# Graph attention on one core: transposing the probabilities by DMA blocks and VectorE instead of TensorE

### What is the reference?

```python
q, k, v = (split_heads(x @ W + b) for W, b in ((Wq, bq), (Wk, bk), (Wv, bv)))
scores = einsum('bhqd,bhkd->bhqk', q, k) / sqrt(64) + beta * adj
scores = where(adj > 0, scores, -9e15)
probs = softmax(scores)
attn = einsum('bhqk,bhkd->bhqd', probs, v)
out = layernorm(x + merge_heads(attn))
```

### What was edited?

ScalarE takes q and k out of PSUM with scale and bias (before, VectorE did). The probabilities of a pair are moved by 16 DMAs, one for each 32x32 block position, from `probs` to the mirrored block of a new buffer `p_mixed`, both in SBUF; VectorE's transpose, which turns every 32x32 block in place, then gives `p_turned`. The rounded pieces and the remainders are taken from `p_turned`. The PSUM bank of the transposes becomes a second bank for the sums. The semaphore that freed the projection banks becomes three, since ScalarE now frees those of q and k and VectorE those of v. Both sums of a pair stand at the end of TensorE's stage, and the DMA issues are spread over the stages.

```diff
+        p_mixed = in_piece(0, 2048, 1024, F32, "p (h g n) -> p h g n", h=2, g=GB)
+        p_turned = in_piece(0, 3072, 1024, F32, "p (h g n) -> p h g n", h=2, g=GB)
-        pT_ps = bank("pT_ps")
-        attn_ps = bank("attn_ps")
+        attn_ps = [bank("attn_ps0"), bank("attn_ps1")]
...
# SyncE
+            def move_probs(i, hp):
+                wait_alone(sp, exp_ready, halves(i, hp, 1))
+                wait_alone(sp, p_is_turned, halves(i, hp, 0) - 1)
+                for a in range(4):
+                    for b in range(4):
+                        queries, keys = (slice(n * BLOCK, (n + 1) * BLOCK) for n in (a, b))
+                        sp.dma_start(p_mixed[keys, :, :, queries].rearrange("p h g n -> p (h g) n"),
+                                     probs[queries, :, :, keys].rearrange("p h g n -> p (h g) n"))\
+                          .then_inc(p_loaded, 16)
+            def stage(i, hp, first, last, far):
+                scored = stage_before(i, hp, 1, first)
+                if hp == PAIRS - 1 and not first:
+                    store_y(i.before())
+                if scored:
+                    move_probs(*scored)
+                if hp == 0 and not last:
+                    load_adj(i)
+                if hp == 4 and far and not last:
+                    load_next_x(i)
+                if hp == PAIRS - 1 and not last:
+                    load_y(i, first)
...
# GpSimd
                     summed = stage_before(i, hp, 2, first)
-                    if summed:
-                        add_to_y(*summed, 0)
+                    if 1 <= hp < 3:
+                        fill_y(i, range(2 * hp - 2, 2 * hp))
                     qk_rest(i, hp, 0)
                     qk_rest(i, hp, 1)
                     if summed:
-                        add_to_y(*summed, 1)
-                    if hp < 2:
-                        fill_y(i, range(2 * hp, 2 * hp + 2))
+                        for half in range(2):
+                            add_to_y(*summed, half)
...
# TensorE
+            def bank_free(i, k, first):
+                if k < BANKS and first:
+                    return
+                i, k = (i, k - BANKS) if k >= BANKS else (i.before(), k - BANKS + TILES)
+                for hp in range(PAIRS):
+                    if k in (Q_AT[hp], K_AT[hp]):
+                        pe.wait_ge(qk_free, qk_of(i, hp, k == K_AT[hp]))
+                for tile, at in V_AT.items():
+                    if k == at:
+                        pe.wait_ge(v_free, v_nth(i, tile))
...
-                if summed:
-                    transpose_probs(*summed, 0)
                 project(i, hp, 0, first)
-                if summed:
-                    attend(*summed, 0, spread=hp == 2 and not last)
-                    transpose_probs(*summed, 1)
                 if scored:
                     scores(*scored)
                 project(i, hp, 1, first)
                 if summed:
+                    attend(*summed, 0, spread=hp == 2 and not last)
                     attend(*summed, 1)
...
# ScalarE
             def qk_rounded(i, hp, is_k):
...
+                act.activation(qk32[:, is_k, :], ps_of(i, k)[:, :], ACT.Identity, bias=bias,
+                               scale=down).then_inc(qk_free, 1)
...
             def pT_hi_of(i, hp, half):
-                act.wait_ge(pT_ready, halves(i, hp, half))
-                act.activation(pT_hi[:, half, :, :], pT_ps[:, :].rearrange("p (g n) -> p g n", n=N),
-                               ACT.Copy, scale=P_SCALE).then_inc(pT_rounded, 1)
+                act.wait_ge(p_is_turned, halves(i, hp, half))
+                since(act, attn_ready, halves(i, hp, half) - 2)
+                act.activation(pT_hi[:, half, :, :], p_turned[:, half, :, :], ACT.Copy,
+                               scale=P_SCALE).then_inc(pT_rounded, 1)
...
# VectorE
-            def qk_out(i, hp, is_k):
...
+            def turn_probs(i, hp, half):
+                if half == 0:
+                    dve.wait_ge(p_loaded, i.count(PAIRS * 256, hp * 256 + 256))
+                since(dve, pT_split, halves(i, hp, half) - 2)
+                dve.transpose(p_turned[:, half, :, :].rearrange("p g n -> p (g n)"),
+                              p_mixed[:, half, :, :].rearrange("p g n -> p (g n)")).then_inc(p_is_turned, 1)
...
             def mask_scores(i, hp, half):
...
+                if half == 0:
+                    wait_alone(dve, p_loaded, i.count(PAIRS * 256, hp * 256))
...
             def stage(i, hp, first, last):
...
+                if summed:
+                    for half in range(2):
+                        turn_probs(*summed, half)
+                for tile in V_TILES[hp]:
+                    v_rest(i, tile)
...
-                qk_out(i, hp, 0)
+                if scored:
+                    mask_scores(*scored, 0)
+                    mask_scores(*scored, 1)
+                if hp == 2 and not first:
+                    y_stats(i.before(), 1)
+                    variances(i.before(), range(GB))
                 if summed:
                     attn_out(*summed, 0, spread=hp == 2 and not last)
-                if scored:
-                    mask_scores(*scored, 0)
-                if summed:
-                    pT_lo_of(*summed, 1)
-                if scored:
-                    mask_scores(*scored, 1)
-                qk_out(i, hp, 1)
-                if summed:
                     attn_out(*summed, 1)
```

More of the change, by code:

```diff
@@ L254, in resnorm_attention @@
         proj_ready = sem("proj_ready")
-        proj_free = sem("proj_free")
+        first_free = sem("first_free")
+        v_free = sem("v_free")
+        qk_free = sem("qk_free")
         v_hi_ready = sem("v_hi_ready")
@@ L261, in resnorm_attention @@
         exp_ready = sem("exp_ready")
-        pT_ready = sem("pT_ready")
+        p_loaded = sem("p_loaded")
+        p_is_turned = sem("p_is_turned")
         pT_rounded = sem("pT_rounded")
@@ L371, in load_y @@
                 sp.dma_start(y[1 - i.parity], x_g[i.next().index()]).then_inc(y_loaded, 16)
-            def group(i, first=False, last=False, far=True):
[L374 to L381, removed]
+            def move_probs(i, hp):
[19 more added lines that the diff above has]
+                    load_y(i, first)
+            def group(i, first=False, last=False, far=True):
+                for hp in range(PAIRS):
+                    stage(i, hp, first, last, far)
             for g in range(GB):
@@ L401, in _ @@
             group(END, last=True)
+            move_probs(END, PAIRS - 1)
             for part in range(2):
@@ L471, in project @@
                     pe.wait_ge(w_split, slot(W_K if is_k else W_Q, hp) + 1)
-                pe.wait_ge(proj_free, tiles(i, k, -BANKS))
+                bank_free(i, k, first)
                 hi_x, lo_x = (xT[i.parity][:, e, :, :] for e in range(2))
@@ L519, in transpose_x @@
                 done.then_inc(proj_ready, 1)
[L521 to L526, removed]
             def spread_x(i):
                 pe.wait_ge(x_step, i.count(X_STEPS, 7))
-                pe.matmul(attn_ps[:, ALL_AT:], ones_b[:, :], diag[:, 0, :], start=True, stop=True)\
+                pe.matmul(attn_ps[0][:, ALL_AT:], ones_b[:, :], diag[:, 0, :], start=True, stop=True)\
                   .then_inc(x_spread, 1)
@@ L535, in attend @@
                 pe.wait_ge(pT_split, halves(i, hp, half))
-                since(pe, attn_scaled, halves(i, hp, half) - 1)
+                since(pe, attn_scaled, halves(i, hp, half) - 2)
                 if hp % (PAIRS // 2) == 0 and half == 0:
-                    pe.wait_ge(proj_free, tiles(i, V_AT[(GB - 1, 2 * hp // PAIRS)]))
+                    pe.wait_ge(v_free, v_nth(i, (GB - 1, 2 * hp // PAIRS)))
                 if spread:
@@ L542, in attend @@
                 for g in range(GB):
-                    to = attn_ps[:, g * VS:g * VS + HD + 1]
+                    to = attn_ps[half][:, g * VS:g * VS + HD + 1]
                     p_hi, p_lo = pT_hi[:, half, g, :], pT_lo[:, half, g, :]
@@ L553, in stage @@
                     if first:
-                        pe.wait_ge(proj_free, FIRST_TILES)
+                        pe.wait_ge(first_free, FIRST_TILES)
                     else:
@@ L560, in stage @@
                     pe.wait_ge(w_step, OTHERS_SCALED - 3)
-                    pe.matmul(attn_ps[:, :2 * P], ones_b[:, :], diag[:, 0:2, :].rearrange("p a b -> p (a b)"),
+                    pe.matmul(attn_ps[0][:, :2 * P], ones_b[:, :], diag[:, 0:2, :].rearrange("p a b -> p (a b)"),
                               start=True, stop=True).then_inc(w_spread, 1)
-                if summed:
-                    transpose_probs(*summed, 0)
                 project(i, hp, 0, first)
-                if summed:
-                    attend(*summed, 0, spread=hp == 2 and not last)
-                    transpose_probs(*summed, 1)
                 if scored:
@@ L587, in _ @@
                 if n >= BANKS:
-                    pe.wait_ge(proj_free, n - BANKS + 1)
```

(79 more changed lines are left out.)

### Where does the old version spend its time?

One profiled execution on the slowest core, in us unless ns is written; L12 is line 12 of the kernel. 1 busy time (PEld: TensorE's weight loads), 2 busy tenths in 40 slices (PEclk: granted clock), 3 DMA queues, 4 the chain that ended last, 5 costly groups with the idle time before them and its releaser, 6 DMA issues.

```text
span 2794.7 us, 62634 instructions
## 1 busy us (share of the span) xinstructions
PE 2739.2 (98%) x22331; PEld 1571.5 (56%) x22331; DVE 2116.6 (76%) x6655; ACT 1274.9 (46%) x2869; POOL 985.1 (35%) x911
## 2 busy tenths in 40 slices
PE   5999999999999999999999999999999999999997
PEld 2555555555555555555555555555555555555554
DVE  7777777777777777777777777777777777777765
ACT  2544444444444444444444444444444444444434
POOL 1333333333333333333333333333333333333332
PEclk7999999999999999999999999999999999999998
DMA  6211222202222112222022221122221122220211
GB/s 182 49 32 43 73 73 73 56 24 67 73 73 73 37 37 72 73 73 69 25 54 73 73 73 44 30 73 72 73 69 32 46 73 73 73 47 27 73 47 46
DMA packets 444930, 170.83 MB, mean 61 GB/s; under 512 B 384928, under 2 KB 410528, under 8 KB 444640
## 3 DMA queue, kind: packets, MB, share of 16 engines
q1 hardware_dynamic: 444464, 166.48, 23.8%
q0 software_dynamic: 176, 0.40, 0.1%
HBM read 116.53 MB, written 50.33 MB: 60 GB/s over the span
## 4 chain that ended last, share of the span: by engine, by line
PE 97%; DVE 2%; ACT 0%; issue 0%; DMA 0%; POOL 0%; SPq 0%; POOLq 0%; DVEq 0%; ACTq 0%
PE proj_ps L477 18%; PE proj_ps L478 18%; PE proj_ps L479 18%; PE proj_ps L496 9%; PE proj_ps L495 9%; PE proj_ps L497 9%; PE pT_ps L525 6%; PE score_ps L510 5%; PE attn_ps L545 2%; PE attn_ps L547 2%; PE attn_ps L546 2%; DVE w_max L722 0%; DVE w_lo L727 0%; DMA x_in<-in_x_dram 0%; DVE v_max L722 0%
## 5 line engine op out<-in xcount | busy, mean ns | idle before, releaser
L654 ACT ACTIVATE w_raw<-w_raw,negmax 128x128 f32<-128x128 f32 x1536 | 490.5, 390 | 261.0 <-DVE negmax L927 256.9
L660 ACT ACTIVATE w_raw<-pT_ps 128x512 f16<-128x512 f32 x384 | 228.9, 596 | 671.1 <-PE pT_ps L525 671.1
L419 POOL TENSOR_TENSOR k_lo<-qk,k_hi 128x512 f16<-128x512 f32 x192 | 246.2, 1282 | 722.4 <-ACT k_hi L621 722.4
L927 DVE CUSTOM_DVE_ANT_0 w_raw<-score_ps,mask,s_back 128x128 f32<-128x128 f32 x1536 | 445.9, 347 | 36.9 <-PE score_ps L510 33.8
L477 PE MATMUL proj_ps<-xT_even,w_hi 128*128 128x512 f16 x1152 | 439.1, 381 | 6.3 <-DVE w_lo L727 6.3
L478 PE MATMUL proj_ps<-xT_even,w_hi 128*128 128x512 f16 x1152 | 438.0, 380 | 0.0
L479 PE MATMUL proj_ps<-xT_even,w_lo 128*128 128x512 f16 x1152 | 437.8, 380 | 0.0
L477 PE MATMUL proj_ps<-w_raw,w_hi 128*128 128x512 f16 x1152 | 437.6, 380 | 0.0
L478 PE MATMUL proj_ps<-w_raw,w_hi 128*128 128x512 f16 x1152 | 436.6, 379 | 0.0
L479 PE MATMUL proj_ps<-w_raw,w_lo 128*128 128x512 f16 x1152 | 436.6, 379 | 0.0
L910 DVE SCALAR_TENSOR_TENSOR v_lo<-proj_ps,v_hi 128x384 f16<-128x384 f32 x256 | 142.7, 558 | 295.7 <-ACT v_hi L628 295.1
(11 more groups left out here) (119 smaller groups left out, 5484.0 us busy)
## 6 DMA issues: line engine op xcount, KB each, us to landing
x_in<-in_x_dram SPq DMA_DIRECT2D x128, 384.0 KB, 6.8
y_even<-in_x_dram SPq DMA_DIRECT2D x16, 1536.0 KB, 8.2
w_raw<-in_x_dram SPq DMA_DIRECT2D x16, 1536.0 KB, 9.0
out_dram<-y_even SPq DMA_DIRECT2D x16, 1536.0 KB, 6.0
out_dram<-w_raw SPq DMA_DIRECT2D x15, 1536.0 KB, 6.0
adj_in<-in_adj_dram SPq DMA_DIRECT2D x32, 256.0 KB, 2.8
w_raw<-in_L_gnn_Wv_dram SPq DMA_DIRECT2D x6, 384.0 KB, 9.6
w_raw<-in_L_gnn_Wq_dram SPq DMA_DIRECT2D x6, 384.0 KB, 7.7
```

The lines of the kernel that those rows point to most:

```text
L419: pool.tensor_tensor(lo[:, hp % 2, :], qk32[:, is_k, :], hi[:, hp % 2, :], ALU.subtract).then_inc(qk_ready, 1)
L654: done = act.activation(probs[:, half, g, :], probs[:, half, g, :], ACT.Exp, bias=negmax[:, at:at + 1], scale=-1.0)
L660: act.activation(pT_hi[:, half, :, :], pT_ps[:, :].rearrange("p (g n) -> p g n", n=N), ACT.Copy, scale=P_SCALE).then_inc(pT_rounded, 1)
L927: done = dve.tensor_tensor_reduce(probs[:, half, g, :], score_ps[half][:, rows], mask[:, i.parity, g, :], s_back[:, i.parity:i.parity + 1] ...
```

### How long did it take before?

| | before |
|---|---|
| median time | 2796.58 us |
| profiled execution, its own time | 2796.52 us |
| its span | 2794.7 us |
| TensorE (PE) busy | 2739.2 us, 98% |
| VectorE (DVE) busy | 2116.6 us, 76% |
| ScalarE (ACT) busy | 1274.9 us, 46% |
| GpSimd (POOL) busy | 985.1 us, 35% |
| DMA queue of SyncE (q1), share of 16 engines | 23.8% |
| granted TensorE clock, mean | 0.99 |
| exponentials of one head, four of them in a row | 1.28 us |

### What happened to the run time?

Change in run time: +54.3%.

| | before | after |
|---|---|---|
| median time | 2796.53 us | 4315.28 us |
| ratio, with its 95% interval | | 1.5433 (1.5406 to 1.546) |
| one stage (time / 192) | 14.57 us | 22.48 us |
| span of the profiled execution | 2794.7 us | 4318.6 us |
| granted TensorE clock, mean | 0.99 | 0.841 |

Each time is the median of four runs. The change makes the kernel slower, as forecast, but by 1519 us where 233 us were forecast; the time lies far above the range.

A forecast was written before the change was run, and what follows sets the result against it. VectorE's round was to bind: 10.8 us of work plus 4.7 to 5.2 us idle waiting for the moves, 15.5 to 16.0 us a stage, 2980 to 3070 us. Forecast 3030 us, range 2700 to 3300 us.

The forecast's parts named there:

- the engine-side gain: TensorE's chain without the probability transposes: 168 us shorter, 0.87 us of each 14.57 us stage, about 2630 us if nothing else bound.
- VectorE's work after the change: VectorE per stage: 11.0 us, less two takings of q and k at 0.81 us, plus two transposes at 0.68 us, some 10.8 us.
- The step that failed: Time for a pair's 16 DMAs, from issue to landing: 5.5 to 6 us in all, moving 4096 pieces of 128 bytes.
- The last term: What 16 issues in a row add to the 2 us start and 3 us transfer, within 5.5 to 6 us in all.
- Start and rate: Within the moves' time: 2 us estimated as start, and 3 us for 0.5 MB at some 170 GB/s.
- The rest of the round: VectorE's stage apart from the moves: the forecast stage of 15.5 to 16.0 us less 5.5 to 6 us of moves.
- The way to the other side: Moves within SBUF land in 3.5 us or less, VectorE's round fits under TensorE's 13.7 us: about 2640 us; chance of faster 0.23.

### Why the prediction named the right mechanism and missed the size

**The main cause.** The probabilities of each pair are moved by 16 DMAs that one queue issues one after the other, one every 0.65 us; with 1.9 us for the last to land that is 11.7 us (12.1 us on average over the pairs), and it stands in a round that VectorE cannot leave: mask, exponentials, moves, turn, mask. With the moves left out, so that the 32x32 blocks are turned but not mirrored, and all else of the change kept, the kernel took 2628.33 us; with them it took 4315.28 us. So the moving costs 1687 us, 8.8 us in each of 192 stages. That issues rather than pieces set it, three runs show: 16 moves of half the pieces left the time at 4273.59 us; the same pieces in four moves, which also leave the blocks unmirrored, brought it to 2965.84 us; the same 16 moves shared between two issuing engines brought it to 3477.12 us.

**What the prediction had right.**

- It took the engine-side gain as 168 us, the chain's 6% in TensorE's transposes, and 2630 us if nothing else came to bind. The kernel without moves took 2628.33 us.
- It put VectorE's work after the change at 10.8 us a stage, two takings of q and k against two transposes. It is 2063.4 us / 192 = 10.7 us.
- It said that VectorE would stand before its transposes, waiting for moves that can only begin after its own masking. VectorE's idle time there is 2132.3 us, 11.1 us a stage, where 4.7 to 5.2 us had been forecast. With a second buffer and the turning put behind the next masking, the same 16 moves took the kernel to 3141.57 us, so the round is the larger part of the loss.

**The step that failed.** The prediction gave the 16 moves 5.5 to 6 us: 2 us to start, 3 us for 0.5 MB at the rate seen in the load of x, and so half a microsecond to one microsecond for 16 issues. The last term is the one that was mis-sized. The moves took 12.1 us on average, and in the undisturbed pair of 11.7 us, 9.8 us are the 15 steps from one issue to the next, ten to twenty times what had been allowed. Start and rate were not far off: with the same 0.5 MB in four moves, each piece staying in its partitions, 4.5 us went by from the first issue to the last landing, where the two terms make 5 us. But the load of x comes in four DMAs, so its rate says nothing of what 16 issues cost, and a transfer's time to land, which was read too, does not show how far apart two can be issued.

The rows that were read gave no price of an issue, but the trace of the kernel before had one. Its timeline of SyncE, the issues of the load of x and of the adjacency:

```profile
1053.00 10.97 SPq L353 DMA_DIRECT2D x_in<-in_x_dram  x4
1074.03 0.37 SPq L348 DMA_DIRECT2D adj_in<-in_adj_dram  x1
```

No issue in that trace is shorter than 0.37 us. Even at that, 16 of them in a row are 5.9 us, the whole of what the prediction had for the moves.

**The rest of the round** was nearly right. The prediction's stage less its moves is 15.5 - 5.5 = 10.0 us. Measured it is 22.48 - 12.1 = 10.4 us with 16 moves, and with four moves, which take 4.8 us on average, 2965.84 us / 192 - 4.8 us = 10.7 us. Put into the prediction's own sum, 12.1 us of moves and 10.0 us of the rest would have been 22.1 us a stage, 4240 us, within 2% of the time. So the mechanism was right, and the size of one term was wrong.

**The way to the other side** was that the moves land in 3.5 us or less. It did not come near: four DMAs with the same pieces needed 4.5 us, and the kernel with them, at 2965.84 us, was still 6% slower than the one before.

**What stays open.** In the kernel with the moves out of the round, 345 us remain above the time before. For a stretch of 32 us in a group the chain lies on the issuing queue, where the loads of x and the store of y stand among the moves; how much of the 345 us this makes was not measured by itself. Nor was a version run that issues fewer, larger moves with the blocks properly mirrored.

### What carries over to other kernels?

Count DMAs before bytes: 16 small moves in a row on one queue cost 16 issue steps, here 0.65 us each, and from 128 to 1024 pieces of 128 bytes neither the bytes nor the pieces in them change that much. Before work goes from an engine to DMAs, draw the round that the DMAs close; a move that a later instruction of the same in-order engine waits for is paid in full, less only what that engine can do meanwhile, while the same moves a stage ahead of their use cost less than a quarter as much above the time before (345 us against 1519 us). If the row for the price is missing, look in the trace for DMAs issued back to back and read the step between them; the shortest issue there gives a lower estimate, here 0.37 us against the 0.65 us of the moves.

### What did the runs show of the hardware that was not expected?

The step between two issues of these moves hardly depends on their size: 0.645 us for 128 pieces of 128 bytes, 0.654 us for 256 and 0.70 us for 1024; the landing goes from 1.82 to 1.90 and 2.43 us. It does not stay so for every DMA: in the kernel after, the four loads of x, of 3072 pieces each, took 7.16 us to issue, 1.79 us each. Some issues of the moves take longer, such as one of 1.41 us among fifteen of 0.60 to 0.65 us; why, no run shows. The Trainium skill, "DMA: Bandwidth & Descriptors", section "Issuing engines are not separate DMA queues", says that issuing from several engines only saves the time to initiate, "which is usually small relative to the DMA itself". The trace agrees with the first half, and here the saved time was the larger part: the 15 steps of a pair are 9.8 us, a landing is 1.9 us, and two issuing engines took 838 us off. The Trainium skill, "Perfetto Trace Analysis", section 'What "DMA-bound" means', names, among the things that can bind a kernel's DMAs, an issuing engine whose track is solid with DMA slices, and says that large descriptors are what matters then. Here SyncE's track is solid for some 10 of the 22 us of a stage, and the run with fewer DMAs of the same pieces gained 1349 us without larger pieces.

TensorE's clock was lower after it had idled. First a row of TensorE's timeline in the kernel after, with the idle time before it in brackets; then stretches of the same kernel: from and to, length, busy us (instructions) of TensorE, granted clock, DMA share, GB/s.

```profile
1638.14 0.23 PE L572 MATMUL attn_ps<-v_hi,w_raw 128*128 128x65 f16 x1 [3.77 <-DVE w_raw L940]
```

```profile
1638.10:1639.40 1.30, 1.26 (x24) 0.53 0.95 383
1639.40:1641.30 1.90, 1.90 (x11) 0.50 0.01 2
1641.30:1647.10 5.80, 5.80 (x31) 0.97 0.07 11
```

After an idle stretch of 3.8 us before its sums, TensorE was granted 0.50, the lower level of 1.2 GHz, for some 3 us, and then nearly the full 2.4 GHz again. Stretches like this bring the mean of the whole execution down to 0.841, from 0.99 before. No cost of them shows in the time: TensorE is on 0% of the chain, since VectorE's round sets the pace.
